# Relational attention: running sums as eight long scans per half instead of one hundred short ones

**Trace summary.** The page is one execution under the profiler, slowest core; times in us unless marked ns, Lnnn a source line. Parts: engine busy times, 40 slices in busy tenths (PEclk is TensorE's granted clock), DMA queues, the critical chain, the costliest instruction groups (busy, mean ns, idle before and its releaser), DMA issues.

```text
span 8314.5 us, 183595 instructions
## 1 busy us (share of the span) xinstructions
PE 3044.1 (37%) x68209; PEld 2672.4 (32%) x68209; DVE 5826.6 (70%) x20147; ACT 1077.4 (13%) x2576; POOL 5530.6 (67%) x5711
## 2 busy tenths in 40 slices
PE   3766366655666556664666640000010000100000
PEld 3766355545555545553555530000000000000000
DVE  6877588886888778886888856777747777433232
ACT  0000022222222212221222210000000000000000
POOL 4677577763777547772777627777667777377776
PEclk9888788887888878887888875555555555555555
DMA  2233244441444324442444422222222222221121
GB/s 97 73 81 81 59 145 168 166 165 60 168 165 163 132 96 165 162 167 83 141 165 164 165 73 67 66 67 70 62 77 70 71 70 65 62 53 52 50 52 47
DMA packets 299211, 853.21 MB, mean 103 GB/s; under 512 B 121431, under 2 KB 122408, under 8 KB 269528
## 3 DMA queue, kind: packets, MB, share of 16 engines
q1 hardware_dynamic: 93976, 593.04, 18.1%
q0 software_dynamic: 184096, 199.72, 12.4%
q10 hardware_dynamic: 21024, 59.38, 2.2%
HBM read 289.31 MB, written 562.03 MB: 102 GB/s over the span
## 4 chain that ended last, share of the span: by engine, by line
POOL 35%; DVE 35%; issue 17%; PE 8%; DMA 3%; DVEq 1%; ACT 1%; SPq 0%; POOLq 0%; ACTq 0%
POOL gath L486 32%; DVE rows L1392 10%; DVE rows L1396 10%; DVE qx L1043 6%; PE psH L677 4%; DVE tab L1043 3%; PE psO L762 1%; POOL qsel L486 1%; POOL nodes L486 1%; DVEq L1042 1%; DMA gath<-rgcn_table,reli 1%; DVE msgs L1254 1%; DVE Z L961 1%; DMA rgat_table<-tab 1%; DVE fa L1013 1%
## 5 line engine op out<-in xcount | busy, mean ns | idle before, releaser
L486 POOL DMA_INDIRECT gath<-rgat_table,reli x1568 | 1499.8, 956 | 498.9 <-issue 498.9
L486 POOL DMA_INDIRECT qsel<-pna_table,srci x1232 | 1200.6, 974 | 772.9 <-issue 372.8
L677 PE MATMUL psH<-Z,qx 128*128 128x64 bf16 (+1 forms) x23100 | 1513.6, 204 | 346.0 <-DVE qx L1043 341.9
L677 PEld LDWEIGHTS psH<-Z,qx 128*128 128x128 bf16 x23100 | 1356.8, 105 | 484.1 <-DVE qx L1043 481.4
L486 POOL DMA_INDIRECT XT<-pna_table,srci x1232 | 1195.7, 971 | 375.5 <-issue 369.7
L1392 DVE SCALAR_TENSOR_TENSOR rows<-rows,negs_now,msgs 128x128 f32<-128x128 f32 x3136 | 1083.2, 345 | 158.2 <-ACT msgs L883 107.2
L677 PE MATMUL psH<-QN,qx 128*128 128x64 bf16 x10080 | 1162.4, 204 | 0.0
L677 PE MATMUL psH<-Z,tab 128*128 128x64 bf16 (+1 forms) x15400 | 995.1, 200 | 251.8 <-DVE tab L1043 249.8
L1396 DVE SCALAR_TENSOR_TENSOR rows<-rows,cont_now,msgs 128x128 f32<-128x128 f32 x3136 | 1081.9, 345 | 0.0
L677 PEld LDWEIGHTS psH<-QN,qx 128*128 128x128 bf16 x10080 | 994.0, 106 | 0.0
L677 PEld LDWEIGHTS psH<-Z,tab 128*128 128x128 bf16 x15400 | 871.1, 103 | 329.0 <-DVE tab L1043 328.0
(11 more groups left out here) (319 smaller groups left out, 7003.3 us busy)
## 6 DMA issues: line engine op xcount, KB each, us to landing
runs<-rows SPq DMA_DIRECT2D x224, 1792.0 KB
runs<-rows SPq DMA_DIRECT2D x56, 1008.0 KB
gath<-in_pna_near ACTq DMA_DIRECT2D x116, 384.0 KB
runs<-rows SPq DMA_DIRECT2D x28, 924.0 KB
qx<-rgat_spread SPq DMA_DIRECT2D x56, 448.0 KB, 5.4
gath<-rgat_table,reli POOLq DMA_INDIRECT x1568, 2.5
runs<-rows SPq DMA_DIRECT2D x56, 448.0 KB
qsel<-pna_table,srci POOLq DMA_INDIRECT x1232
```

The lines of the kernel that those rows point to most:

```text
L486: pool.indirect_dma_start(dst, None, table, bass.IndirectOffsetOnAxis(ap=idx, axis=0), **({} if bound is None else dict(bounds_check=bound ...
L677: last = nc.tensor.matmul(psH[:, c * w:(c + 1) * w], hots[s % RING][:, c * P:(c + 1) * P], part[:, s, :], start=False, stop=False)
```

**Old kernel.**

| what | value |
|---|---|
| median of 3 executions | 8294.93 us (8289.83 to 8298.2) |
| the profiled execution: time, span | 8316.29 us, 8314.5 us |
| VectorE busy | 5826.6 us (70%) |
| GpSimd busy | 5530.6 us (67%) |
| TensorE busy | 3044.1 us (37%) |
| ScalarE busy | 1077.4 us (13%) |
| chain that ended last | POOL 35%, DVE 35%, issue 17%, PE 8%, DMA 3% |

**Reference program.**

```python
def _rgat_conv(x, src, dst, etype, W, Q, K, b):
    xw = jnp.einsum('ni,rio->rno', x, W)
    qn = jnp.einsum('rno,roh->rnh', xw, Q)
    kn = jnp.einsum('rno,roh->rnh', xw, K)
    alpha = jax.nn.leaky_relu(qn[etype, dst] + kn[etype, src], NEG_SLOPE)
    amax = jax.ops.segment_max(alpha, dst, num_segments=n)
    ex = jnp.exp(alpha - amax[dst])
    denom = jax.ops.segment_sum(ex, dst, num_segments=n)
    attn = ex / (denom[dst] + 1e-16)
    out_j = xw[etype, src].reshape(-1, H, hc // H)
    agg = jax.ops.segment_sum(attn[:, :, None] * out_j, dst, num_segments=n)
    return agg.reshape(n, hc) + b

h = jax.nn.relu(_rgat_conv(x, src, dst, edge_types, W1, Q1, K1, b1))
return _rgat_conv(h, src, dst, edge_types, W2, Q2, K2, b2)
```

**Patch.** The query scores and the running sums of the relational layers are laid out column by column in flat buffers, each column with one extra element that carries the value of the half before; a zero multiplier at each column's start lets one scan run over many columns. Per half, VectorE makes 4 scans of 232 elements (query scores) and 4 of 493 (sums). ScalarE copies the query scores into the flat order and writes the multipliers (`turn_scores`), spreads the exponentials of the decay over all 68 columns (`weights`), and copies the sums back into the order of the store (`turn_runs`), after which it, and no longer VectorE, releases the store. The step that multiplied the decay by the continuation flag is folded into an addition before the exponential.

```diff
--- before.py
+++ after.py
@@ -271,6 +271,24 @@
         parts_g = [x[:, :, :].rearrange("p t f -> p (t f)").bitcast(bf16)[:, 0:T * GAT.GW].rearrange(
             "p (t w) -> p t w", t=T) for x in (Bn, Y, Z)]
 
+        LED = BIGB + 1
+        QFLAT, MFLAT = RGAT.QW * LED, RGAT.A * LED
+        at = 0
+        msgs_flat = msgs[:, at:at + MFLAT]
+        at += MFLAT
+        decay_flat = msgs[:, at:at + MFLAT]
+        at += MFLAT
+        q_flat = [msgs[:, at + k * QFLAT:at + (k + 1) * QFLAT] for k in range(2)]
+        at += 2 * QFLAT
+        stay_flat = [msgs[:, at + k * QFLAT:at + (k + 1) * QFLAT] for k in range(2)]
+        rows_flat = rows[:, 2 * BIGB * RGAT.W:2 * BIGB * RGAT.W + MFLAT]
+
+        def by_column(flat):
+            return flat.rearrange("p (c j) -> p c j", j=LED)
+
+        def by_head(flat):
+            return flat.rearrange("p (k d j) -> p k d j", k=RGAT.H, j=LED)
+
         psT = [ctx.enter_context(nc.psum_tensor(f"psT{k}", [P, 512], f32)) for k in range(2)]
         psO = [ctx.enter_context(nc.psum_tensor(f"psO{k}", [P, 512], f32)) for k in range(2)]
         psS = [ctx.enter_context(nc.psum_tensor(f"psS{k}", [P, 512], f32)) for k in range(2)]
@@ -326,6 +344,11 @@
         picked_in = sem("picked_in")
         msgs_free = sem("msgs_free")
         stage_sems += [picked_in, near_in, near_ready, onehot_ready, onehot_used, parts_ready, picked_done, picked_free, msgs_free]
+        q_turned = sem("q_turned")
+        q_first_ready = sem("q_first_ready")
+        runs_scanned = sem("runs_scanned")
+        runs_turned = sem("runs_turned")
+        stage_sems += [q_turned, q_first_ready, runs_scanned, runs_turned]
         zero_rows = sem("zero_rows")
         zero_filled = sem("zero_filled")
         final_stored = sem("final_stored")
@@ -861,9 +884,55 @@
                                              expo[:, :, 0:a.H], ACT.Exp).then_inc(msgs_ready, 1)
                 if picks:
                     act.wait_ge(near_in, 16 * (2 * pairs(BIGB) + 2))
+                attention_ends(a)
+
+            def attention_ends(a):
                 func(cB[0:a.A, :], cB[0:a.A, :], ACT.Exp)
                 func(cC[0:a.A, :], cC[0:a.A, :], ACT.Exp)
                 func(fw[:, 0:2, 0:a.H], fw[:, 0:2, 0:a.H], ACT.Exp)
+
+            def relational_attention():
+                a, qv, rv = RGAT, dst_scores(RGAT.QW), run_rows(RGAT.W, BIGB)
+
+                def turn_scores(b, h):
+                    act.wait_ge(spread_in[h], b * 16 + 16)
+                    act.sem_inc(gathering, 1)
+                    nc.scalar.activation(by_column(q_flat[h])[:, :, 1:].rearrange("p c j -> p j c"), qv[:, h],
+                                         ACT.Copy).then_inc(q_turned, 1)
+                    nc.scalar.activation(by_column(stay_flat[h])[:, :, 1:],
+                                         bc(cont[:, cols(b, h, BIGB)].unsqueeze(1), [P, a.QW, BIGB]),
+                                         ACT.Copy).then_inc(q_turned, 1)
+
+                def weights(b, h):
+                    act.wait_ge(scores_ready, b * 2 + h + 1)
+                    nc.scalar.activation(by_head(decay_flat)[:, :, :, 1:],
+                                         bc(decay[:, :, :].unsqueeze(2), [P, a.H, a.D1, BIGB]),
+                                         ACT.Exp).then_inc(msgs_ready, 1)
+                    nc.scalar.activation(by_head(msgs_flat)[:, :, a.D, 1:].rearrange("p k j -> p j k"), expo[:, :, :],
+                                         ACT.Exp).then_inc(msgs_ready, 1)
+
+                def turn_runs(b, h):
+                    act.wait_ge(runs_scanned, b * 2 + h + 1)
+                    nc.scalar.activation(rv[:, h, :, 0:a.A].rearrange("p j c -> p c j"), by_column(rows_flat)[:, :, 1:],
+                                         ACT.Copy).then_inc(runs_turned, 1)
+                    act.wait_ge(runs_turned, b * 2 + h + 1)
+                    act.sem_inc(block_done[h], 1)
+
+                def half(b, h, more):
+                    weights(b, h)
+                    if more:
+                        turn_scores(b + h, 1 - h)
+                    turn_runs(b, h)
+
+                act.wait_ge(q_first_ready, 1)
+                act.sem_inc(gathering, 1)
+                turn_scores(0, 0)
+                with act.Fori(0, pairs(BIGB) - 1) as b:
+                    for h in range(2):
+                        half(b, h, True)
+                half(pairs(BIGB) - 1, 0, True)
+                half(pairs(BIGB) - 1, 1, False)
+                attention_ends(a)
 
             layer_norm()
             group_copies(0)
@@ -944,7 +1013,7 @@
                 if k == 0:
                     layer_norm()
                 pair_copies(0, GROUPS, per_slot=True)
-                edge_attention(RGAT)
+                relational_attention()
                 if k:
                     layer_norm()
                 end()
@@ -1152,7 +1221,10 @@
                 attend(last, 0, picks > 0)
                 attend(last, 1)
 
-                last = rv[:, 1, n - 1, :]
+                attention_end(a, key, rv[:, 1, n - 1, :])
+
+            def attention_end(a, key, last):
+
                 copy(before_c[:, 0:a.A].rearrange("p (k d) -> p k d", k=a.H),
                      bc(last[:, a.A:].unsqueeze(2), [P, a.H, a.D1]))
                 st.add(V.memset(cA[:, 0:1], -BIG))
@@ -1194,6 +1266,79 @@
                 tt(Z[:, :, :].rearrange("p t (k d) -> p t k d", k=a.H), n4[:, :, :, 0:a.D],
                    bc(hw1[:, :, 0:a.H].unsqueeze(3), [P, T, a.H, a.D]), ALU.mult)
 
+
+            def relational_attention(key):
+
+                a, n = RGAT, BIGB
+                landed, rv = rows_in[key], run_rows(RGAT.W, BIGB)
+                for k in range(2):
+                    st.add(V.memset(by_column(stay_flat[k])[:, :, 0:1], 0.0))
+                st.add(V.memset(by_column(decay_flat)[:, :, 0:1], 0.0))
+                st.add(V.memset(by_column(rows_flat)[:, :, n:], 0.0))
+                st.do(V.memset(maxrun[:, :, :], -BIG))
+                dve.sem_inc(q_first_ready, 1)
+                dve.wait_ge(q_first_in[key], 16)
+                copy(by_column(q_flat[0])[:, :, 0], qlast[:, :])
+                st.reset()
+
+                def attend(b, h, last=False):
+
+                    u = b * 2 + h
+                    block_masks(b, h, n, etyf)
+                    dve.wait_ge(q_turned, u * 2 + 2)
+                    dve.sem_inc(gathering, 1)
+                    for c in range(0, a.QW, a.R):
+                        some = slice(c * LED, (c + a.R) * LED)
+                        st.do(scan(q_flat[h][:, some], stay_flat[h][:, some], q_flat[h][:, some], 0.0, ALU.mult, ALU.add))
+                    q = by_column(q_flat[h])
+                    if not last:
+                        st.add(V.tensor_copy(by_column(q_flat[1 - h])[:, :, 0], q[:, :, n]))
+                    tt(onehot[:, :, :], bc(iota_f[:, 0:REL].unsqueeze(1), [P, n, REL]),
+                       bc(extra_now[:, :].unsqueeze(2), [P, n, REL]), ALU.is_equal)
+                    tt(qsel[:, :, :, :], q[:, :, 1:].rearrange("p (k r) j -> p j k r", k=a.H),
+                       bc(onehot[:, :, :].unsqueeze(2), [P, n, a.H, REL]), ALU.mult)
+                    st.do(V.tensor_reduce(expo[:, :, :], qsel[:, :, :, :], AX.X, ALU.add))
+
+                    dve.wait_ge(landed[h], (b + 1) * 16 * n)
+                    dve.sem_inc(gathering, 1)
+                    tt(score[:, :, :], expo[:, :, :], gath[:, h, :, F:F + a.H], ALU.add)
+                    st.do(V.scalar_tensor_tensor(score[:, :, :], score[:, :, :], 0.2, score[:, :, :], ALU.mult, ALU.max))
+                    for k in range(a.H):
+                        st.add(scan(maxrun[:, k, 1:], negs_now[:, :], score[:, :, k], maxrun[:, k, 0:1], ALU.add, ALU.max))
+                    st.wait()
+                    st.add(V.tensor_tensor(expo[:, :, :], score[:, :, :], maxrun[:, :, 1:].rearrange("p k j -> p j k"),
+                                           ALU.subtract))
+                    tt(decay[:, :, :], maxrun[:, :, 0:n], maxrun[:, :, 1:], ALU.subtract)
+                    st.do(V.scalar_tensor_tensor(decay[:, :, :], decay[:, :, :], 0.0,
+                                                 bc(negs_now[:, :].unsqueeze(1), [P, a.H, n]), ALU.min, ALU.add))
+                    dve.sem_inc(scores_ready, 1)
+                    dve.wait_ge(runs_free[h], b + 1)
+                    st.add(V.tensor_copy(rv[:, h, :, a.A:], maxrun[:, :, 1:].rearrange("p k j -> p j k")))
+                    st.add(V.tensor_copy(by_column(msgs_flat)[:, :, 0], by_column(rows_flat)[:, :, n]))
+                    copy(maxrun[:, :, 0:1], maxrun[:, :, n:])
+
+                    dve.wait_ge(msgs_ready, u * 2 + 2)
+                    m4 = by_head(msgs_flat)[:, :, :, 1:].rearrange("p k d j -> p j k d")
+                    for j in range(0, n, WEIGH):
+                        few = slice(j, j + WEIGH)
```

(20 more changed lines are left out.)

**Predicted.** The prediction took GpSimd to bound the relational layers, so only their ends counted: 12.2 - 4.1 - 1.5 - 2.2 + 0.5, about 5 us per layer, 10 us for both, giving 8285 us, range 8266 to 8300.

**After the run.** The kernel now needs 1.2% more time.

The changed kernel takes 8398.28 us (median of 4, 8388.53 to 8412.84) against 8296.57 us for the kernel before on the same chip: a ratio of 1.0122, 95% interval 1.0106 to 1.0138, 102 us slower. The profiled execution has a span of 8397.5 us.

What follows compares the result with a forecast made beforehand.

Steps and rivals of the forecast that it cites:

- The loop is bound by GpSimd and not by VectorE: Relational layers: GpSimd's gathers take 35.8 us per half in the first layer, while VectorE idles 8.6 us per half.
- The work inside the loop is done in VectorE's slack and costs nothing: Inside the loop: short scans shrink from about 18 to 6.5 us per half, ScalarE gains about 7, all under 35.8.
- A quieter VectorE might shorten some gathers: GpSimd's gathers in the relational layers: some might get a little shorter; nothing was put for it.
- The way to a slower time: Relational layers: long scans and strided copies add 40 ns to each of 1568 gathers, 63 us; slower at 0.09.
- The layers' ends save 5 us each: After each relational layer's last gather: the exposed end gets about 5 us shorter, 10 us for both layers.
- The 12.2 us of short scans: At each layer's end: 68 scans before the store of the sums become four long ones of about 4.1 us.
- turning the sums back: At each layer's end: ScalarE's added copies of the sums before the store, estimated at 2.2 us.

**Why the prediction was wrong.**

The main cause: the two relational layers run at the pace of GpSimd's 1568 gathers, and a gather is held until the two-input VectorE instruction that it meets has ended. The change made the instructions longer. The column layout took the relation's selection from 1.09 to 1.74 us and each weighing from 0.62 to 0.99 us, and a scan of 493 elements lasts 1.19 us where one of 28 lasted 0.26. The gathers' busy time rose from 1499.8 to 1602.0 us, 102 us, and the kernel by 102 us. Cutting the multiplications into pieces of 128 elements brought the loss down to 24 us, and cutting the long scans as well to 10 us, 0.09% (0 to 0.18%), with everything else of the change in place; joining four dense weighings of the kernel before into one of 2.01 us cost 79 us with nothing of the change in it.

- **The loop is bound by GpSimd and not by VectorE: right.** VectorE's busy time fell by 497 us and its wait for gathered rows rose from 474.3 to 949.4 us over both layers; inside the loop nothing of it was gained.
- **The work inside the loop is done in VectorE's slack and costs nothing: the step that failed.** I took a gather's 1.25 us as fixed and asked only whether VectorE and ScalarE fit under it. They do. But here the engine with slack lengthened the binding engine's instructions. The trace of the kernel before had it: gathers of 1.72 us beside a selection, 0.94 us elsewhere, and a mean of 956 ns above the common 940.
- **A quieter VectorE might shorten some gathers (put at nothing): the wrong sign.** VectorE became quieter in sum and the gathers longer, since what counts is how long one instruction lasts and where in the gathers' rhythm it falls. Beyond 0.94 us each, the 1568 gathers take 24 us in the kernel before, the largest parts at its selections (8.8) and weighings (4.1), and 126 us in the changed one.
- **The way to a slower time, long scans and strided copies that disturb the gathers by 40 ns each, 63 us: the right effect, mostly by other instructions, too small and too unlikely.** It was 65 ns each (102.2 us over 1568), I put it at 0.09, and the 40 ns had no row behind them. The larger part came from the strided multiplications, which I had costed as unchanged: the time that held gathers lost at the selection and the weighing rose from 12.9 to 106.4 us, by 93. The long scans of the sums came to 8 us and those of the query scores to 6.5 (the three come to more than 102 because small holds of the kernel before went).
- **The layers' ends save 5 us each: mis-sized.** From the step that takes the larger of the score and its fifth to the fetch of the sums to be mended, the second layer's end took 22.62 us before and 21.74 after, 0.9 us saved; the first layer's took 22.63 and 22.70, nothing saved. The row at which the second layer's end starts in the kernel before (it ends at 7140.19), and the timeline after:

```profile
7117.57 0.28 DVE L1108 SCALAR_TENSOR_TENSOR score<-score 128x112 f32<-128x112 f32 x1
```

```profile
7204.06 0.27 DVE L1305 SCALAR_TENSOR_TENSOR score<-score 128x112 f32<-128x112 f32 x1
...
7206.15 1.79 ACT L908 ACTIVATE msgs<-decay 128x1904 f32<-128x1904 f32 x1 [21.98 <-DVEq L1314]
...
7208.34 4.04 DVE L1030 TENSOR_TENSOR msgs<-gath,msgs 128x448 f32<-128x448 f32 x4 [1.66 <-ACT msgs L911]
7212.53 4.84 DVE L1123 TENSOR_TENSOR_SCAN rows<-msgs 128x493 f32<-128x493 f32 x4
7217.46 3.61 ACT L916 ACTIVATE rows<-rows 128x1904 f32<-128x1904 f32 x1 [9.24 <-DVEq L1332]
...
7225.80 1.00 POOL L509 DMA_INDIRECT fixed<-runs,fix_i  x1 [23.72 <-DMA runs<-rows]
```

  The 12.2 us of short scans became 4.84 (estimated 4.1), but turning the sums back took 3.61 us (2.2 was put in with no row behind it) and the weighing 4.04 in place of 2.60 (estimated as unchanged).

That ScalarE's copies, or the store and load that now start during the selection, slow the gathers is ruled out as a main cause: with all of them in place and only VectorE's instructions cut short the loss was 10 us, some 8 of them at the layers' ends, and without any of them but with the multiplications on columns it was 83 us.

The Trainium skill, "SBUF — State Buffer", section "Who interferes with whom", says that a VectorE instruction with two SBUF inputs contends with a GpSimd instruction that reads SBUF, since its second input comes through a read interface that both share, and that what they share is an exclusive lock. The traces agree in what can be seen: every gather held for over 0.06 us stands at a two-input instruction, none at a reduction or a copy. A VectorE instruction that comes second does not show it: in the kernel before the selection lasts 1.09 us whether a gather started in the 0.3 us before it or not. The same section reports `tensor_tensor` as not stalling a DMA; here it does, by 1.02 us on each of 56 gathers, and the measurement decides. That it is the gather's reading of its indices that is held is not shown by any run, and stays open.

Of four long scans in a row only the first ever held a gather, and the traces show how that comes about. A held gather ends 0.75 us after the scan and the next starts 0.30 us later; the scans follow one another every 1.22 us and the gathers every 1.25. So the gathers that start inside the other three scans do so with only 0.02 to 0.17 us of the scan left, in all 645 cases of the four kernels that have these scans. A gather alone takes 0.94 us, which here ends more than 0.75 us after the scan, and none of them is held.

**What to carry to other kernels.**

Where GpSimd's indirect gathers set the pace, look for gathers that take longer than the common one and at the two-input VectorE instruction that ends just before they do; keep every such instruction short (here about 0.4 us), even at the price of more of them in sum. Saving time on the engine with slack was worth nothing inside this loop, and making its single instructions longer cost: merging four multiplications into one made VectorE 0.6 us per half faster and the kernel 79 us slower. Before a layout is changed for one instruction's sake, cost every other instruction that reads or writes it.

**What the runs showed of the hardware.**

- A gather that starts well inside a two-input VectorE instruction (the earliest one held started 0.05 us after its start) ended 0.67 to 0.83 us after that instruction, whatever its length: 1.09, 1.19, 1.74 and 2.01 us all held one. One that started just before it, or in its first 0.04 us, was not held by it. A one-input reduction of 1.09 us held none of 135.
- Dense against columns of 29 floats (a step of 116 bytes): a VectorE multiplication of 896 elements took 1.09 and 1.74 us, of 448 elements 0.62 and 0.99 us. ScalarE's pass over 896 elements took 0.96 us writing in order and 1.82 us turning, over 1904 elements 1.79 and 3.64 us. The Trainium skill, "SBUF — State Buffer", section "Door 1: The DMA port swizzle", says that SBUF has lines of 16 bytes and that each access that crosses to a new one pays a penalty; the traces agree, in that the same multiplication takes 1.09 us dense and 1.74 us in steps of 116 bytes.
- Scans of 493 elements took 1.19 us, of 232 0.64 us, of 116 0.40 us, of 28 0.26 us.
